# Swapping rows instead of a second projection, and a new place for the experts in a transformer block

### What does this kernel compute?

```python
xn = _layernorm(x)
q, k, v = proj(xn, W_Q), proj(xn, W_K), proj(xn, W_V)
q = q * cos + _rotate_half(q) * sin
k = k * cos + _rotate_half(k) * sin
attn = softmax(einsum('bhqd,bhkd->bhqk', q, k) / sqrt(8))
ctx = einsum('bhqk,bhkd->bhqd', attn, v)
scores = softmax(xn @ Wg.T); w, idx = top_k(scores, 2); w = w / w.sum(-1)
h = silu(xn @ W1[e].T) * (xn @ W3[e].T); y_e = h @ W2[e].T
out = x + ctx @ W_O.T + sum(w_e * y_e)
```

### Which lines change?

- For batches 1 to 7 the projections with turned weights (`qrot`, `krot`) fall away. VectorE multiplies the one projection by cos and by sin; four transfers for q and four for k swap blocks of 32 rows of the product with sin (`rope_b`) into `rest`, and GpSimd adds that. The weights' order of rows and the sin table's signs are laid out for it. `q` moves from step 10 to 7, `k` to 11A, and GpSimd splits q in step 8 and k in step 12 instead of both in 12.
- The sends are spread otherwise over the steps, and the second half's waits are by halves of the tiles.
- The experts stand behind step 5 instead of 3; results are loaded in three calls of steps 6, 8 and 9; the combines on VectorE start one step later; ScalarE does one Exp of a column behind its experts.

```diff
-    (4, "A", "out", -1), (4, "B", "v1", 2), (5, "A", "maxT", 2), (6, "A", "ctxT", 0), (9, "A", "maxT", 3),
-    (10, "A", "ctxT", 1), (10, "B", "q", 2), (11, "A", "qrot", 2), (11, "B", "k", 2), (12, "A", "krot", 2),
+    (4, "A", "out", -1), (4, "B", "v1", 2), (5, "A", "maxT", 2), (6, "A", "ctxT", 0), (7, "A", "q", 2), (8, "A", "qrot", 2), (9, "A", "maxT", 3),
+    (10, "A", "ctxT", 1), (11, "A", "k", 2), (12, "A", "krot", 2),
...
-        if (_b, _s) > (ROUTE + 1, ROUTED_AT - STEPS) and (_s < 12 or _b >= B - 2):
-            _m = min((2, 2, 2, 1)[_s % NT], 2 * TILES - _n)
+        if (_b, _s) > (ROUTE + 1, ROUTED_AT - STEPS):
+            _m = min(2 if _b >= B - 2 and (_b, _s) < (B - 1, 4) else ((2, 2, 2, 1) if _s < 8 else (0, 0, 1, 1))[_s % NT], 2 * TILES - _n)
...
-EXPERTS_AT = 3
+EXPERTS_AT = 5
+RESULTS_AT = (6, 8)
...
+    if kind in ("qrot", "krot"):
+        return b == -2
...
+            def turn_pairs(qk, b):
+                wait(sp, misc_emptied, use_no(b - 2, "qk"[qk], 2, 0) + 1)
+                sp.wait_ge((q_split, k_split)[qk], b)
+                for i in range(4):
+                    to, of = 32 * i, 32 * (i ^ 1)
+                    sp.dma_start(rest[to:to + 32, qk, :], rope_b[of:of + 32, qk, :]).then_inc(
+                        (q_turned, k_turned)[qk], 16)
...
+                if (b, s) == (-1, 3) or s == 7 and 0 <= b < B - 2:
+                    turn_pairs(0, b + 2)
+                if (b, s) == (-1, 3) or s == 11 and 0 <= b < B - 2:
+                    turn_pairs(1, b + 2)
...
-                if (b, s) == (B - 1, EXPERTS_AT + 1):
-                    load_results(range(0, B // 4))
-                if (b, s) == (B - 1, EXPERTS_AT + 3):
-                    load_results(range(B // 4, B // 2))
+                if (b, s) == (B - 1, RESULTS_AT[0]):
+                    load_results(range(0, 1))
+                if (b, s) == (B - 1, RESULTS_AT[1]):
+                    load_results(range(1, 2))
+                if (b, s) == (B - 1, 9):
+                    load_results(range(2, 4))
...
                 expert_loop(act, tile)
+                nc.scalar.activation(root[:, 0:1], var[:, 0:1], ACT.Exp)
...
+                    nc.vector.tensor_tensor(rope_a[:, qk, :], filled, cos_sb[:], ALU.mult)
+                    nc.vector.tensor_tensor(rope_b[:, qk, :], filled, sin_sb[:], ALU.mult).then_inc(misc_emptied, 1)
...
-                i = STEPS * (b - B + 1) + s - 2 * NT
+                i = STEPS * (b - B + 1) + s - 2 * NT - 1
...
+                if s in split_at(b) and 1 <= b + 2 < B:
+                    base, qk = seq_at[("s", b, s)], split_at(b).index(s)
...
+                    wait(pool, (q_turned, k_turned)[qk], at(4 * 16 * (b + 2), 4 * 16, d))
+                    link(nc.gpsimd.tensor_tensor(a, a, r, ALU.add), base, 1, d)
...
-                    if n == TILES:
-                        pool.wait_ge(first_sent, 16 * TILES)
+                    if k == 1 and t % (TILES // 2) == 0:
+                        half = t // (TILES // 2)
+                        pool.wait_ge(first_sent[half], 16 * (TILES // 2))
```

More of the change, by code:

```diff
@@ L237, in block_kernel @@
         rows_kept, first_pairs = sem("rows_kept"), sem("first_pairs")
+        q_turned, k_turned = sem("q_turned"), sem("k_turned")
         late_made, late_turned, late_copied, late_logits, logits_kept = (
@@ L244, in block_kernel @@
         slots_known, experts_known = sem("slots_known"), sem("experts_known")
-        first_sent, second_sent, dest_moved = sem("first_sent"), sem("second_sent"), sem("dest_moved")
+        first_sent, second_sent, dest_moved = [sem("first_sent0"), sem("first_sent1")], sem("second_sent"), sem("dest_moved")
         xt_loaded = [sem(f"xt_loaded{i}") for i in range(4)]
@@ L541, in step @@
                 if (b, s) == (-1, 8):
-                    pe.wait_ge(misc_emptied, ORDER[(b, "krot", 2)] + 1)
+                    pe.wait_ge(misc_emptied, ORDER[(b, "k", 2)] + 1)
                     late_rows()
@@ L862, in rotated_weights @@
                 for src, dst in ((wqT, wqr), (wkT, wkr)):
-                    s2, d2 = (a[:].rearrange("p (n two h) -> p n two h", two=2, h=PAIRS) for a in (src, dst))
-                    nc.vector.tensor_scalar(d2[:, :, 0, :], s2[:, :, 1, :], -1.0, None, ALU.mult)
-                    last = nc.vector.tensor_copy(d2[:, :, 1, :], s2[:, :, 0, :])
+                    s2, d2 = (a[:].rearrange("p (hh two m) -> p hh two m", hh=2, two=2) for a in (src, dst))
+                    for two in (0, 1):
+                        last = nc.vector.tensor_scalar(d2[:, :, two, :], s2[:, :, 1 - two, :], -1.0, None, ALU.mult)
                 last.then_inc(rot_made, 1)
@@ L922, in shared @@
                 else:
[L923 to L930, removed]
+                    if kind in "qk" and b + rel >= 1:
+                        dve.wait_ge((q_split, k_split)["qk".index(kind)], at(b + rel, 1, d))
+                    qk, filled = "qk".index(kind[0]), bank(b, kind)
+                    if b == -2:
+                        dst, table = (rope_a, cos_sb) if kind in "qk" else (rope_b, sin_sb)
+                        nc.vector.tensor_tensor(dst[:, qk, :], filled, table[:], ALU.mult).then_inc(misc_emptied, 1)
+                        if kind in ("qrot", "krot"):
+                            dve.wait_ge(misc_emptied, ORDER[(-2, kind, 2)] + 1)
+                            split(qk)
+                        return
+                    nc.vector.tensor_tensor(rope_a[:, qk, :], filled, cos_sb[:], ALU.mult)
+                    nc.vector.tensor_tensor(rope_b[:, qk, :], filled, sin_sb[:], ALU.mult).then_inc(misc_emptied, 1)
             def step(b, s, d):
@@ L1172, in more_constants, with split_at @@
                 assert made[0] == CONSTANTS
+            def split_at(b):
+                return (9, 10) if b < 0 else (8, 12)
             M_LINKS, S_LINKS = 3, 4
@@ L1180, in _ @@
                         tot += M_LINKS
-                    if (bb, ss) == (-1, 9) or ss == 12 and 2 <= bb + 2 < B:
-                        seq_at[("s", bb)] = tot
-                        tot += 2 * S_LINKS
+                    if ss in split_at(bb) and 1 <= bb + 2 < B:
+                        seq_at[("s", bb, ss)] = tot
+                        tot += S_LINKS
             PER = GROUPS * M_LINKS + 2 * S_LINKS
@@ L1207, in step @@
                 if s == 1 and 0 <= b + 1 < B:
-                    wait(pool, misc_emptied, use_no(b - 1, "krot" if b <= 0 else "v1", 2, d) + 1)
+                    wait(pool, misc_emptied, use_no(b - 1, {-1: "krot", 0: "k"}.get(b, "v1"), 2, d) + 1)
                     if b >= 1:
@@ L1224, in step @@
                     send(SENDS[(b, s)])
[L1225 to L1239, removed]
+                if s in split_at(b) and 1 <= b + 2 < B:
+                    base, qk = seq_at[("s", b, s)], split_at(b).index(s)
+                    wait(pool, (q_written, k_written)[qk], at(2 * len(RUNS) * 16 * (b + 2), 2 * len(RUNS) * 16, d))
+                    wait(pool, misc_emptied, use_no(b, "k" if b == -1 else "qk"[qk], 2, d) + 1)
+                    a, r = rope_a[:, qk, :], rest[:, qk, :]
+                    wait(pool, (q_turned, k_turned)[qk], at(4 * 16 * (b + 2), 4 * 16, d))
+                    link(nc.gpsimd.tensor_tensor(a, a, r, ALU.add), base, 1, d)
+                    link(nc.gpsimd.tensor_copy(parts[:, qk, 0, :], a), base, 2, d)
+                    link(nc.gpsimd.tensor_tensor(r, a, parts[:, qk, 0, :], ALU.subtract), base, 3, d)
+                    link(nc.gpsimd.tensor_copy(parts[:, qk, 1, :], r), base, 4, d)
+                    nc.gpsimd.tensor_tensor(parts[:, qk, 2, :], r, parts[:, qk, 1, :], ALU.subtract).then_inc(
+                        (q_split, k_split)[qk], 1)
                 if (b, s) == (-2, 12):
@@ L1253, in send @@
                         pool.wait_ge(late_made, 1)
-                    if n == TILES:
-                        pool.wait_ge(first_sent, 16 * TILES)
-                        nc.gpsimd.iota(rows[:, :, D].bitcast(I32), pattern=[[P, TILES]], base=TILES * P,
-                                       channel_multiplier=1).then_inc(dest_moved, 1)
-                        pool.wait_ge(dest_moved, 1)
+                    if k == 1 and t % (TILES // 2) == 0:
+                        half = t // (TILES // 2)
+                        pool.wait_ge(first_sent[half], 16 * (TILES // 2))
+                        nc.gpsimd.iota(rows[:, t:t + TILES // 2, D].bitcast(I32), pattern=[[P, TILES // 2]],
+                                       base=(TILES + t) * P, channel_multiplier=1).then_inc(dest_moved, 1)
+                        pool.wait_ge(dest_moved, half + 1)
                     nc.gpsimd.indirect_dma_start(
                         out=slots, out_offset=bass.IndirectOffsetOnAxis(ap=slot[:, k, t:t + 1], axis=0),
-                        in_=rows[:, t, :], in_offset=None).then_inc((first_sent, second_sent)[k], 16)
+                        in_=rows[:, t, :], in_offset=None).then_inc(
```

(6 more changed lines are left out.)

### Where does the old version spend its time?

How to read it: one execution, slowest core, us unless ns; L and a number is a source line. 1 busy time by engine, 2 the same in 40 slices (tenths; PEclk the granted TensorE clock), 3 DMA queues, 4 the chain that set the end, 5 groups by cost and what they waited for, 6 DMA issues and landing times.

```text
span 626.2 us, 14474 instructions
## 1 busy us (share of the span) xinstructions
PE 564.9 (90%) x4959; PEld 299.3 (48%) x4960; DVE 481.4 (77%) x878; ACT 412.6 (66%) x774; POOL 250.6 (40%) x399
## 2 busy tenths in 40 slices
PE   4539999999999998889999999998999999999885
PEld 2214333332333332233233333335999999999422
DVE  5999798798888889999988898995454545454683
ACT  2103777786786876577687788886665656565693
POOL 4262007105212500612676586672444444444410
PEclk9755999999999999999999999997999999999998
DMA  6443661670563456045047228311222222221581
GB/s 191 132 104 102 102 116 35 148 123 13 132 126 60 105 103 113 22 116 109 32 114 146 71 59 181 91 42 51 61 65 64 63 63 63 63 63 52 147 224 51
DMA packets 64045, 58.21 MB, mean 93 GB/s; under 512 B 7101, under 2 KB 59837, under 8 KB 62637
## 3 DMA queue, kind: packets, MB, share of 16 engines
q1 hardware_dynamic: 59672, 48.63, 35.1%
q0 software_dynamic: 4320, 8.89, 4.5%
HBM read 28.78 MB, written 28.32 MB: 91 GB/s over the span
## 4 chain that ended last, share of the span: by engine, by line
PE 63%; DVE 15%; ACT 13%; issue 5%; DMA 1%; POOL 1%; SPq 1%; ACTq 0%
PE ps L652 15%; PE ps L598 13%; PE ps L563 13%; ACT probs L732 11%; PE ps L664 8%; DVE negm L941 7%; PE ps L510 4%; PE ps L482 3%; PE ps L576 2%; ACT ctx_sb L772 1%; PE ps L647 1%; PE ps L506 1%; PE ps L489 1%; PE ps L477 1%; POOL slots L1260 1%
## 5 line engine op out<-in xcount | busy, mean ns | idle before, releaser
L732 ACT ACTIVATE probs<-ps 128x512 f32<-128x512 f32 x512 | 279.8, 598 | 90.3 <-PE ps L563 85.5
L941 DVE TENSOR_REDUCE negm<-ps 128x2 f32<-128x1024 f32 x256 | 309.0, 1222 | 33.7 <-PE ps L576 26.5
L576 PE MATMUL ps<-k_st,q_st 48*128 48x512 bf16 x512 | 170.6, 400 | 13.1 <-DVE negm L941 13.1
L563 PE MATMUL ps<-q_st,k_st 51*128 51x512 bf16 x512 | 170.7, 388 | 6.0 <-ACT probs L732 1.0
L598 PE MATMUL ps<-probs,v_st 128*32 128x256 f32 x2048 | 164.1, 392 | 9.8 <-ACT ctx_sb L772 4.5
L652 PE MATMUL ps<-xn,probs 128*118 128x128 f32 x852 | 107.0, 276 | 0.0
L1282 POOL DMA_INDIRECT results<-v_stage,y_to x71 | 68.0, 957 | 89.7 <-DVE v_stage L1113 87.4
L563 PEld LDWEIGHTS ps<-q_st,k_st 51*128 51x128 bf16 x512 | 39.7, 93 | 128.1 <-ACT probs L732 93.5
L652 PEld LDWEIGHTS ps<-xn,probs 128*118 128x118 f32 x852 | 100.7, 185 | 0.0
L1120 DVE TENSOR_TENSOR parts<-rest,ps 118x384 f32<-118x384 f32 x71 | 39.4, 555 | 77.6 <-PE ps L652 69.7
L598 PEld LDWEIGHTS ps<-probs,v_st 128*32 128x32 f32 x2048 | 41.2, 108 | 89.9 <-issue 82.7
(11 more groups left out here) (148 smaller groups left out, 466.9 us busy)
## 6 DMA issues: line engine op xcount, KB each, us to landing
terms<-parts SPq DMA_DIRECT2D x32, 192.0 KB
q_st<-terms SPq DMA_DIRECT2D x14, 384.0 KB, 5.7
k_st<-terms SPq DMA_DIRECT2D x14, 384.0 KB, 8.9
slots<-blank SPq DMA_DIRECT2D x12, 387.0 KB, 7.5
xt<-slots SPq DMA_DIRECT2D x71, 64.5 KB, 1.8
terms<-parts SPq DMA_DIRECT2D x32, 128.0 KB
w_sb<-in_w SPq DMA_DIRECT2D x16, 176.0 KB
x_sb<-in_x SPq DMA_DIRECT2D x8, 256.0 KB, 4.8
```

Source lines behind the costliest of these rows:

```text
L563: nc.tensor.matmul(score_bank(b, s, j), k_st[par][own, h // 2, kb * P:(kb + 1) * P], q_st[par][own, h // 2, :], start=True, stop=True).the ...
L576: last = nc.tensor.matmul(ps_m[:, 2 * half + hh, :], q_st[mb][own, 2 * mg + pr, qb * P:(qb + 1) * P], k_st[mb][own, 2 * mg + pr, :], start ...
L732: nc.scalar.activation(probs[:, n % 8, :], score_bank(b, s, j), ACT.Exp, scale=float(HD) ** -0.5).then_inc(probs_made, 1)
L941: nc.vector.tensor_reduce(negm[:, g % 2, qb, 2 * pr:2 * pr + 2], ps_m[:, 2 * half:2 * half + 2, :], axis=AX.X, op=ALU.max, negate=True).th ...
```

### How fast was the old version?

| what | value |
|---|---|
| median of 3 runs | 629.24 us (627.1 to 633.44) |
| the profiled execution's own time | 627.98 us |
| its span in the profile | 626.2 us |
| TensorE (matmul) busy | 564.9 us, 90% |
| VectorE busy | 481.4 us, 77% |
| ScalarE busy | 412.6 us, 66% |
| GpSimd busy | 250.6 us, 40% |
| mean granted TensorE clock | 0.960 |

### Faster or slower?

Run time went up by 1.1%.

The changed kernel takes 636.41 us (median of 4 runs, 635.44 to 637.98) against 629.18 us beside it: ratio 1.011, 95% interval 1.0077 to 1.0143, so 7.2 us slower. Its profiled execution has a span of 634.7 us (before 626.2) and a mean granted TensorE clock of 0.944 (before 0.960).

A forecast was written before the change was run, and what follows sets the result against it. TensorE sets the pace in attention with VectorE close behind; VectorE is fuller in the routing stretch. Gains of 7 (projections), 2.5 (expert wait) and 0.7 (Exp) less 2 (combine) make about 8 us: 629.2 to 621 us, range 614 to 628.

The forecast's parts named there:

- The strongest way to slower: Step 9 and end: GpSimd's combine and late results hold TensorE and VectorE some 8 us each; 636 us; slower by over 1%: 0.09.
- VectorE's crowded steps: Attention part: two of VectorE's four 0.69 us multiplications fall into one half-step, 2.61 us, more than TensorE would need there.
- The steady batches: Batches 1 to 7: two projections off TensorE give 1.0 to 1.9 us a batch, little in the routing batch; 7 us.
- the wait of 2.5 us before L647: Experts' start: starting two steps later puts the last sends behind attention work, so this wait goes, 2.5 us gained.
- the end: Last batch: GpSimd's combine, about 5 us, stands right before the maxima's split TensorE needs in step 9; 2 us charged.
- the Exp: Behind the experts: the Exp there takes 1.28 us; exercising it early should give back about 0.7 us.

### Why was the prediction wrong?

The forecast was 621 us, faster by 8 us; the time was 636.41 us, slower by 7.2 us. **The main cause is the half of the change that puts the experts two steps later.** That half alone (the experts' new place, with the sends, result loads, combines and the Exp laid out for it) made the kernel 9.0 us slower (640.31 against 631.31 us, ratio 1.0131, 1.0075 to 1.0187), while the row swaps alone left it where it was (629.99 against 629.88 us). Most of it is two orders of work, each undone by one move: the experts' first tiles asked for behind four row transfers (5.6 us), and GpSimd's combine ahead of the last split of the maxima (4.5 us).

By ScalarE's copies of the context in the two profiled executions, the change gains 8.0 us up to batch 6 and loses 3.9 us at the start, 2.3 us in batch 6, 2.2 us at the experts' start, 7.4 us between steps 9 and 13 of the last batch and 0.7 us behind them: 8.5 us net, the difference of the two spans.

The strongest way to slower that the prediction named gave 636 us too, by holding TensorE in step 9 and VectorE at the end for some 8 us each while VectorE's crowded steps eat the projections' gain. TensorE was held there, for 5.4 us; the end behind step 13 cost 0.7 us, and the projections' gain was not eaten. So that its number came out is in good part luck.

*The steady batches: right.* The prediction gave the two projections taken off TensorE 1.0 to 1.9 us a batch and little in the routing batch, 7 us in all. The context copies gain 1.6 us from batch to batch (2.22 us late, 0.57 late, 1.06 early at step 13 of batches 0, 1 and 2), 0.2 us in the routing batch, 1.2 and 1.6 us in the two behind it, and from the first copy to batch 6 the change gains 8.0 us. Its reason, that VectorE's two multiplications now crowd one half-step, fits the trace and no run parts it: between the copies of steps 9 and 13 of batch 1 VectorE is busy 11.41 of 11.9 us, before 13.10 of 14.6 us.

*Left out: the start, and the clock.* No term of the sum stood for batch 1, whose swaps have no steps to hide in: GpSimd's split of that batch started at 40.15 instead of 32.06 us, and the first context copy came at 77.39 instead of 73.53 us. Of these 3.9 us, 1.9 us had come by TensorE's second turn of split maxima (64.36 instead of 62.49 us), and 2.0 us came behind it with TensorE's clock, which stayed at its lower level (granted 0.50, so 1.2 of 2.4 GHz) until after 70 us. In an execution of another kernel with the same start it rose before 70 us, and the copy was only 0.87 us late, no more than in three executions without swaps in batch 1 (0.6 to 1.2 us). The Trainium skill, TensorE: Matmul & The Clock Gate, section What's actually happening, says that the lower level is the default, released by activity, and that the moment shifts from run to run; the two executions agree. With batch 1 rotated by projections as before, the whole change took 633.9 us, 2 us less by its ratio to the kernel before (1.0079 against 1.011), though the intervals overlap.

*Left out: batch 6.* TensorE waited 2.3 us there for rows of the maxima. All six profiled kernels with the new spread of the sends have this wait (0.2 to 3.4 us), with swaps or without, and the two with the old spread have none. SyncE issued these rows in time, 3.5 us behind the batch's first context copy as before; why they landed later was not tried.

*Failed: "the last sends land behind attention work: the wait of 2.5 us before L647 should go".* This wait of TensorE for the first expert's tile grew to 5.3 us. The sends did land in time: the last was issued at 428.67 us. But step 5 is one whose maxima's rows SyncE has to transfer; it issued those four from 433.54 to 436.23 us and only then asked for the first tile, at 436.27 us. With the tiles asked for first the wait was 1.5 us and the kernel took 632.2 us, 5.6 us less by the ratio (1.0021 against 1.011). Putting work "behind step 5" put it behind step 5's instructions on every engine, and the queue's were not in the sum. The Trainium skill, DMA: Bandwidth & Descriptors, section Issuing engines are not separate DMA queues, calls the sequencer's time for starting a transfer usually small against the transfer itself; here one issue of these rows took 0.64 us, the four took 2.69 us, and a tile landed in 1.8 us, so the measurement differs.

*Mis-sized: the end.* The mechanism was named (GpSimd's combine right before the split of the last maxima, which TensorE needs in step 9), and charged with 2 us. It cost 7.4 us between steps 9 and 13: TensorE waited 5.4 us, and behind the wait, from 606 to 610 us, its granted clock was 0.50. From the last expert's result to the finished split GpSimd's chain took 13.5 us: 7.5 us until the first results were back, 4.9 us for the combine, 1.1 us for the split. It took 13.3 us before as well, but then TensorE came for the split 14.8 us behind that result, and now 8.2 us behind it. The estimate took the combine's own 5 us but not the 7.5 us ahead of it, nor that the load of the last results stands behind the same rows on SyncE's queue. With the combine behind the split the stall was gone and the kernel took 631.85 us, 4.5 us less by the ratio (1.0039 against 1.011). Not all of it came back: VectorE's combines, started late, then held TensorE for 3.0 us at the very end.

*Right, and small: the Exp.* The 1.28 us, which are a table load, went ahead of the attention steps: ScalarE's first exp behind the experts starts 0.5 us after VectorE's copy of the last expert's result, instead of 1.8 us. That is 1.3 us where 0.7 us was forecast; no run has the Exp alone.

*What the swaps alone lost.* With the row swaps alone the batches up to step 13 of batch 5 gave 6.9 us. They were spent on the late start (4.0 us) and on 3.1 us at the end of batch 5, where, as the trace reads, the split of q among the sends of the old spread made GpSimd late for the maxima. The new spread keeps steps 8 and 9 of that batch free and had no such loss there; it has the wait in batch 6 instead.

With the combine behind the split, the tiles asked for first and batch 1 rotated by projections, all three together, the change took 622.96 us against 631.31 (ratio 0.9872, 0.981 to 0.9934): about where the prediction had it. So the swaps of batches 2 to 7 and the later experts can pay together; what made the change slower was mainly where the combine and the tiles' loads stood in their queues, and in smaller part batch 1's swaps.

### What carries over to other kernels?

When a block of work is moved by some steps, list for every engine and for the transfer queue what now stands ahead of it and behind it; a wait that goes on the engine you look at can come back through a queue of small transfers. Work left behind a block has a chain of its own (result out, result back, combine, the next engine's input): add it up from the block's end and compare it with the steps that are left, not with the duration of one link. And a pipeline's first rounds need their own line in the sum, since a delay that is hidden in the steady rounds is bare there.

### What did the runs show of the hardware?

Taking work off TensorE lowered its clock in a stretch where another engine sets the pace, and that cost no time there. From 255 to 260 us, in the routing batch, the view by windows of the kernel before:

```profile
255.00:260.00 5.00, 4.76 (x43) 1.38 (x42) 4.84 (x6) 3.48 (x7) 4.71 (x6) 1.00 0.01 2
```

and after:

```profile
255.00:260.00 5.00, 4.79 (x35) 1.39 (x39) 4.93 (x6) 2.81 (x6) 3.83 (x5) 0.66 0.04 10
```

In the five microseconds before, TensorE was busy 4.67 us in the kernel before and 3.65 us after; then it ran partly at 1.2 GHz, 35 matmuls in place of 43 in the same busy time. Over that batch all six profiles with the swaps show a mean clock below 1.00 (0.94 to 0.97), and the two without show 1.00.

The lead does shrink by 1.7 us in this stretch (2.93 us ahead at step 13 of batch 3, 1.26 us one group on), but not by the clock. Windows from the one context copy to the next, kernel before and after:

```profile
257.16:272.26 15.10, 12.29 (x114) 4.03 (x112) 14.79 (x21) 9.98 (x20) 8.58 (x15) 1.00 0.40 102
```

```profile
254.23:271.00 16.77, 13.96 (x114) 4.21 (x113) 16.46 (x22) 10.17 (x19) 6.35 (x13) 0.90 0.40 98
```

VectorE is the full engine in both, idle for 0.31 us; the stretch is longer by the 1.67 us more that VectorE works in it, work that stood in the stretch before, where VectorE is busy 14.96 us instead of 17.63 us. Over the whole routing batch, from the copy of its step 1 to that of the next batch's, VectorE is busy 53.13 of 58.11 us before and 53.11 of 57.92 us after.

At the end a stall cost more than its own length. Behind TensorE's wait of 5.4 us for the last split the granted clock was 0.50 from 606 to 610 us, a matmul of the scores took 605 ns instead of 386 ns, and 7.4 us were lost in all.
